# A recommendation tower: fourteen tables looked up by matmul instead of eleven, twelve gathered instead of fifteen

## The diff under test

`RESIDENT` goes from 11 to 14, so that there are seven full pairs; twelve tables are gathered, in three groups of four. `emb` has columns for all four tiles, and gathers no longer wait for transposes. The buffers of the stage behind the lookups are laid over the raw tables' buffer. The last pair's two tables are packed by ScalarE and VectorE, one each.

```diff
--- before.py
+++ after.py
@@ -23,20 +23,20 @@
 TILES = BATCH // P
 
 
-RESIDENT = 11
+RESIDENT = 14
 GATHERED = TABLES - RESIDENT
 
 FIRST_SLOT = 1 + RESIDENT
 
 KNOWN_FIRST = 7
 
-GROUPS = [(0, 4), (4, 4), (8, 4), (12, 3)]
+GROUPS = [(0, 4), (4, 4), (8, 4)]
 NG = len(GROUPS)
 T_BANKS = 3
 
 
 BESIDE_LAYER1 = [(1, 2), (1,), (1,), ()]
-BESIDE_LAYER2 = [(3,), (2, 3), (2, 3), ()]
+BESIDE_LAYER2 = [(), (2,), (2,), ()]
 BEHIND_LAYER2 = [(), (), (), ()]
 
 
@@ -50,7 +50,7 @@
 AHEAD = 3
 HINT_AT = 1
 
-ON_ACT = [(5,), (2, 4), (0,), (0,), (0,), ()]
+ON_ACT = [(5,), (2, 4), (0,), (0,), (0,), (0,), (0,)]
 
 
 
@@ -108,7 +108,7 @@
 
         ids_sb = sb("ids_sb", [P, ids.shape[1]], I32)
         col_sb = ids_sb[:, TILES * GATHERED:].bitcast(F32)
-        emb = sb("emb", [P, 2 * GATHERED, D])
+        emb = sb("emb", [P, TILES * GATHERED, D])
         ident = sb("ident", [P, P])
         table = sb("table", [P, RAW_PAIRS, 2 * most * D])
         high = sb("high", [P, SPLIT_PAIRS, 2 * most * D], F32R)
@@ -121,14 +121,20 @@
         apart = sb("apart", [P, 2, BATCH], I16)
         known = sb("known", [D, 1 + RESIDENT, BATCH])
         xT = sb("xT", [D, MATMULS, QUADS, SLOT_PITCH])
-        inter_s = sb("inter_s", [P, SLOTS * (ROW_PITCH + 1) + 1])
-        pairs_s = sb("pairs_s", [P, K_TILES, K_PAIRS])
-        pairs = sb("pairs", [P, K_TILES, P])
         w_sb = sb("w_sb", [P, W_END])
         w1_sum = sb("w1_sum", [P, HID1])
-        h1 = sb("h1", [P, HID1 // P, P])
-        h2 = sb("h2", [P, HID2 // P, P])
         table_load = sb("table_load", [1, 2])
+
+
+
+        after_tables = table[:].rearrange("p b n -> p (b n)")
+        sizes = (SLOTS * (ROW_PITCH + 1) + 1, K_TILES * K_PAIRS, K_TILES * P, HID1, HID2)
+        begins = [sum(sizes[:i]) for i in range(len(sizes) + 1)]
+        inter_s, pairs_s, pairs, h1, h2 = [after_tables[:, begins[i]:begins[i + 1]] for i in range(len(sizes))]
+        pairs_s = pairs_s.rearrange("s (k i) -> s k i", k=K_TILES)
+        pairs = pairs.rearrange("i (k s) -> i k s", k=K_TILES)
+        h1 = h1.rearrange("i (n s) -> i n s", s=P)
+        h2 = h2.rearrange("i (n s) -> i n s", s=P)
         y_row = sb("y_row", [1, BATCH])
 
 
@@ -145,7 +151,7 @@
         t_bank = [bank[3], bank[4], bank[5]]
         id_bank = l1_bank
 
-        look_banks = [l1_bank, half_bank, l1_bank, half_bank, l1_bank, [y_bank]]
+        look_banks = [l1_bank, half_bank, l1_bank, half_bank, l1_bank, half_bank, l1_bank]
 
         s_ids = sem("s_ids")
         s_warm = sem("s_warm")
@@ -162,7 +168,7 @@
         s_table = {b: sem(f"s_table{b}") for b in range(2, len(PAIRS))}
         s_dense = sem("s_dense")
         s_w = sem("s_w")
-        s_gather = [[sem(f"s_gather{i}_{g}") for g in range(NG)] for i in range(2)]
+        s_gather = [[sem(f"s_gather{t}_{g}") for g in range(NG)] for t in range(TILES)]
         s_first = sem("s_first")
         s_zero = sem("s_zero")
         s_ident = sem("s_ident")
@@ -262,7 +268,7 @@
 
         def rows(t, c):
 
-            return emb[:, t % 2 * GATHERED + c, :]
+            return emb[:, t * GATHERED + c, :]
 
         def w1_pairs(k):
             return w_sb[0:K_PAIRS, W1P + k * HID1:W1P + (k + 1) * HID1]
@@ -307,15 +313,12 @@
 
             for t in range(TILES):
                 for g, (first, n) in enumerate(GROUPS):
-                    if t >= 2:
-
-                        pool.wait_ge(s_tr, NG * (t - 2) + g + 1)
                     for c in range(first, first + n):
                         i = t * GATHERED + c
                         nc.gpsimd.indirect_dma_start(
                             out=rows(t, c), out_offset=None, in_=gathered[c],
                             in_offset=bass.IndirectOffsetOnAxis(ap=ids_sb[:, i:i + 1], axis=0),
-                        ).then_inc(s_gather[t % 2][g], 16)
+                        ).then_inc(s_gather[t][g], 16)
 
         @block.tensor
         def _(pe):
@@ -393,7 +396,7 @@
                 for g in some:
                     if g >= T_BANKS:
                         pe.wait_ge(s_pack[g - T_BANKS], t + 1)
-                    pe.wait_ge(s_gather[t % 2][g], 16 * (t // 2 + 1) * GROUPS[g][1])
+                    pe.wait_ge(s_gather[t][g], 16 * GROUPS[g][1])
                     turn(t, g)
 
             def products():
@@ -462,6 +465,7 @@
                     samples = bass.ds(done * P, P)
                     with nc.tensor.If(p == 1):
 
+                        pe.wait_ge(s_known, RESIDENT - 1)
                         pe.wait_ge(s_kept_last, 1)
                     with nc.tensor.Else():
                         result(done)
@@ -478,9 +482,9 @@
                         look_up(b)
 
                     pe.wait_ge(s_dense, 16)
-                    pe.wait_ge(s_known, RESIDENT - 1)
+                    pe.wait_ge(s_known, RESIDENT - 2)
                     pe.wait_ge(s_w1_sum, 1)
-                    pe.wait_ge(s_pack[3], 1)
+                    pe.wait_ge(s_pack[0], 1)
                     turn_later(1, (0,))
                     nc.tensor.br("pe_done")
                 with nc.body("pe_layers", parent=here, valid_engines=[PE]):
@@ -504,14 +508,11 @@
                             mm = layer1(n, w1_pairs(k), pairs[0:K_PAIRS, k, :], k == K_TILES - 1)
                         if n % 2:
                             mm.then_inc(s_l1, 1)
-                    with nc.tensor.If(p == 1):
-                        turn_later(1, (3,))
+                    with nc.tensor.If(p == 2):
+                        turn_later(2, (2,))
                     with nc.tensor.Else():
-                        with nc.tensor.If(p == 2):
-                            turn_later(2, (2, 3))
-                        with nc.tensor.Else():
-                            with nc.tensor.If(p == 3):
-                                turn_later(3, (2, 3))
+                        with nc.tensor.If(p == 3):
+                            turn_later(3, (2,))
                     for half in range(2):
                         pe.wait_ge((s_h1_act, s_h1_dve)[half], p)
                         for m in range(HID2 // P):
@@ -710,15 +711,19 @@
             for b in range(len(PAIRS) - 2):
                 keep(b)
                 upper_parts(b + 2)
-                pack_first(b)
+                if b < NG:
+                    pack_first(b)
                 for k in ON_ACT[b + 2]:
                     make_mask(b + 2, k)
             act.wait_ge(s_dense, 16)
-            act.wait_ge(s_known, 8)
-            nc.scalar.copy(*pack_known(0, 0, 9))
-            keep(4)
             act.wait_ge(s_known, 10)
-            nc.scalar.copy(*pack_known(0, 9, 2)).then_inc(s_ready, 1)
+            nc.scalar.copy(*pack_known(0, 0, 11))
+            keep(5)
+            act.wait_ge(s_known, 12)
+            nc.scalar.copy(*pack_known(0, 11, 2))
+            act.wait_ge(s_used, first_step[-1])
+            nc.scalar.copy(*pack_looked(RESIDENT - 2)).then_inc(s_ready, 1)
+            nc.scalar.copy(*keep_looked(RESIDENT - 2)).then_inc(s_known, 1)
 
             for t in range(TILES):
                 more = t + 1 < TILES
```

## What the kernel has to compute

```python
e = stack([tbl_f[ids[:, f]] for f in range(26)], axis=1)        # 512 x 26 x 128
combined = concatenate((dense[:, None, :], e), axis=1)          # 512 x 27 x 128
inter = einsum('bfd,bgd->bfg', combined, combined)[:, iu, ju]   # 351 pairs
h = concatenate([dense, inter, dense], axis=1)                  # 512 x 607
h = maximum(h @ W_top1 + b_top1, 0)                             # 512
h = maximum(h @ W_top2 + b_top2, 0)                             # 256
y = h @ W_top3                                                  # 1
```

## The kernel as it stood

| what | value |
|---|---|
| time, median of 3 runs | 105.31 us (104.97 to 106.49) |
| span of the profiled execution | 131.5 us |
| TensorE matmuls busy | 100.8 us, 77% |
| VectorE busy | 65.1 us, 50% |
| ScalarE busy | 53.9 us, 41% |
| GpSimd busy | 66.2 us, 50% |
| chain of waits | TensorE 76%, issue 21% |
| indirect gathers | 60, 1,093 ns mean |
| mean granted TensorE clock | 0.883 |

### One profiled run, no edit

How to read it: one execution, slowest core, us unless ns; L and a number is a source line. 1 busy time by engine, 2 the same in 40 slices (tenths; PEclk the granted TensorE clock), 3 DMA queues, 4 the chain that set the end, 5 groups by cost and what they waited for, 6 DMA issues and landing times.

```text
span 131.5 us, 3431 instructions
## 1 busy us (share of the span) xinstructions
PE 100.8 (77%) x1510; PEld 84.7 (64%) x1510; DVE 65.1 (50%) x111; ACT 53.9 (41%) x82; POOL 66.2 (50%) x66
## 2 busy tenths in 40 slices
PE   6999599999999999821112189962179999999994
PEld 6778377888888888511101178941067898899791
DVE  2699969899899978300000007330015454641511
ACT  4496999593976704000000003900102660571311
POOL 3878888888788878777777102778500000000000
PEclk9999999999999999995555558997557999999999
DMA  3899999996111112122122000212100000000000
GB/s 63 259 295 420 379 401 429 389 382 251 51 42 40 45 45 60 40 60 59 41 60 56 24 0 0 57 42 60 47 12 0 0 0 0 0 0 0 0 0 1
DMA packets 4093, 13.51 MB, mean 103 GB/s; under 512 B 1331, under 2 KB 1333, under 8 KB 3574
## 3 DMA queue, kind: packets, MB, share of 16 engines
q1 hardware_dynamic: 2162, 9.48, 19.6%
q0 software_dynamic: 1920, 3.94, 10.8%
q10 hardware_dynamic: 4, 0.00, 0.0%
HBM read 13.42 MB, written 0.00 MB: 102 GB/s over the span
## 4 chain that ended last, share of the span: by engine, by line
PE 76%; issue 21%; ACT 1%; DVE 0%
PE bank L373 16%; PE bank L410 13%; PE prod L404 12%; PE prod L373 11%; PE bank L520 6%; PE bank L382 5%; PE bank L323 4%; PE prod L429 3%; PE bank L327 3%; PE bank L443 2%; PE bank L436 1%; ACT pairs L733 1%; PE bank L417 0%; PE prod L417 0%; DVE h L634 0%
## 5 line engine op out<-in xcount | busy, mean ns | idle before, releaser
L315 POOL DMA_INDIRECT emb<-in_tbl,ids_sb x60 | 65.6, 1093 | 27.6 <-issue 17.7
L404 PE MATMUL prod<-xT 128*27 128x27 f32 x1024 | 16.2, 208 | 24.6 <-issue 24.6
L540 DVE TENSOR_SCALAR mask<-ids_h,ids_sb 128x1024 fp32r<-128x1024 int16 (+1 forms) x46 | 30.5, 701 | 4.0 <-issue 1.7
L404 PEld LDWEIGHTS prod<-xT 128*27 128x27 f32 x1024 | 13.5, 120 | 27.5 <-issue 27.0
L612 DVE STREAM_TRANSPOSE inter_s<-prod 128x288 f32<-128x288 f32 (+1 forms) x8 | 4.6, 612 | 31.1 <-PE prod L404 31.1
L373 PE MATMUL bank<-mask,high 128*128 128x512 f32 x46 | 15.2, 394 | 0.0
L373 PE MATMUL bank<-mask,low 128*128 128x512 f32 x46 | 15.0, 390 | 0.0
L730 ACT COPY pairs_s<-inter_s 128x117 f32<-128x117 f32 x8 | 2.3, 292 | 29.0 <-DVE inter_s L612 27.7
L410 PE MATMUL bank<-pairs,w_sb 117*128 117x128 f32 x96 | 11.8, 279 | 0.4
L410 PEld LDWEIGHTS bank<-pairs,w_sb 117*128 117x128 f32 x96 | 11.0, 192 | 1.1 <-ACT pairs L733 1.0
L549 DVE TENSOR_TENSOR low<-table,high 128x1024 fp32r<-128x1024 f32 (+1 forms) x9 | 11.7, 1305 | 0.1
(11 more groups left out here) (55 smaller groups left out, 108.8 us busy)
## 6 DMA issues: line engine op xcount, KB each, us to landing
table<-in_resident SPq DMA_DIRECT2D x2, 1024.0 KB, 12.3
w_sb<-in_weights SPq DMA_DIRECT2D x1, 1792.0 KB
table<-in_resident SPq DMA_DIRECT2D x1, 1280.0 KB
table<-in_resident SPq DMA_DIRECT2D x4, 256.0 KB
table<-in_resident SPq DMA_DIRECT2D x2, 512.0 KB
emb<-in_tbl,ids_sb POOLq DMA_INDIRECT x60
ids_h<-in_other_ids SPq DMA_DIRECT2D x1, 896.0 KB
table<-in_resident SPq DMA_DIRECT2D x1, 640.0 KB
```

Of the source, the lines that this page charges most:

```text
L315: nc.gpsimd.indirect_dma_start(out=rows(t, c), out_offset=None, in_=gathered[c], in_offset=bass.IndirectOffsetOnAxis(ap=ids_sb[:, i:i + 1] ...
L404: mm = nc.tensor.matmul(prod[SLOT_PITCH * q:SLOT_PITCH * q + SLOTS, i, 0:SLOTS], x, x, start=True, stop=True)
L540: nc.vector.tensor_scalar(made(step)[:, 0:n, :], ids_h[:, 2 * b:2 * b + n, :], col_sb[:, row:row + 1], None, ALU.is_equal).then_inc(s_mask, 1)
```

## Expected

The prediction took TensorE to bound the kernel in the lookup stage. It summed 105.3 + 13.6 (matmuls) - 1.3 (transposes) - 2 (gather time returned) = 115.6 us, range 112.5 to 118.3, chance of slower 0.94.

## On the chip

The edit cost 8.7% of the run time.

| | kernel before | changed kernel |
|---|---|---|
| time, median | 105.35 us (4 runs) | 114.35 us (4 runs, 114.27 to 114.52) |
| ratio | | 1.087, 95% interval 1.083 to 1.091 |
| span of the profiled execution | 131.5 us | 112.5 us |
| chain of waits, TensorE / issue | 76% / 21% | 94% / 3% |
| indirect gathers | 60 | 48 |

The change makes the kernel 9.0 us slower. The changed kernel's profiled execution took 114.27 us with a span of 112.5, so 1.8 us lie outside the span; the other kernels of this study show the same 1.8.

What follows compares the result with a forecast made beforehand.

Steps and rivals of the forecast that it cites:

- 60 matmuls more in a stage where TensorE runs back to back: Lookup stage: three more tables looked up add 60 matmuls on TensorE before the first products, about 13.6 us more.
- Twelve transposes fewer: TensorE, four tiles: 12 of 60 transposes go, three a tile, taking off 1.3 us.
- Most of the crawl in the profile isn't in the timed runs: First two product sets: 31.4 us of slow running beside gathers in the profile, nearly all absent from timed runs.
- The last gathers land late, and that wait goes: Third tile: waiting for late gathers, ending near 86 us, is plausible; with 48 gathers and no waits this goes.
- Some 2 us come back: Time of the gathers: half of 5.2 us at most is returned, some 2 us likely.
- 5.2 us that it couldn't account for: Timed runs over 100.1 us: at most 5.2 us are crawl, a wait for late gathers, or fixed cost outside the span.
- The strongest rival: Timed runs crawl by 10 us or more; removing 10.5 us gives 107.1 us; chances: faster 0.03, within 2% 0.03.

## Afterwards

### Why the prediction was right, and which step missed

The time, 114.35 us, fell in the predicted range (112.5 to 118.3), 1.25 us below the 115.6 given as likeliest, and the kernel was slower as forecast. The kernel became slower because the three tables looked up in place of being gathered put 60 matmuls, 13.6 us, into a stage that TensorE already filled back to back; 1.3 us of transposes and 3.4 us of stalls in the loop came back. Not every step of the prediction held.

**Main cause: 60 matmuls more in a stage where TensorE runs back to back. Right, in mechanism and size.** The prediction took 13.6 us for them, from 60 like them that took 13.64. In the changed kernel the last lookup pairs take 13.58 us more, back to back at the full clock. With sixty extra matmuls and no other change the kernel before went from 105.1 to 117.6 us, and its lookups took 13.60 us more.

**Twelve transposes fewer, 1.3 us. Right.** Beside layer 2 of a tile, four transposes took 0.44 us where seven had taken 0.77: 0.33 us for the three that are gone. Each of the four tiles has three fewer, which is 1.3 us.

**Most of the crawl in the profile isn't in the timed runs. Right.** The crawl is the slow run of a tile's 128 small products, called a set here, beside gathers. The profile of the kernel before showed 31.4 us of it in the first two sets. In a kernel with the same gathers and the same time (105.2 us), 4.65 us were there, in three sets. The stalls differ: 0.45 to 1.9 us between a few products in that profile, 0.07 to 0.09 us between 13 or 30 in the other kernel. That they have one cause isn't shown.

**The last gathers land late, and that wait goes. Wrong.** The prediction called it plausible that tiles wait for their last gathers, and gave this wait as the source of what comes back. With columns for all tiles and no gather waiting for a transpose, the kernel took 105.29 us, as before. With nothing at all reading the last thirty gathers it took 105.16. There was no such wait to remove. What the gathers cost is the crawl itself: a set of products that takes 2.27 us alone took 3.7 to 4.1 us beside gathers. With the last thirty gathers not issued it vanished, and the time fell to 100.8 us.

**Some 2 us come back. Undersized: it was 3.4.** The prediction took this from 5.2 us that it couldn't account for, and named crawl as one of three things they could be, but in its sum only the wait had a reason to go. That the range still held the time is in part luck: the 2 us stood for a wait that didn't exist, and were near what came back for another reason. Before, three sets crawl and lose 4.65 us. In the changed kernel the lookups end 13 us later and there are twelve gathers fewer, so the gathers are nearly over when the loop starts: only the first set crawls (3.48 us, 1.21 too many). 4.65 - 1.21 = 3.44 us. The 5.2 us that the prediction left open were 1.8 us outside the span, as in every run, and crawl. The crawl, 4.65 us, was larger than the 3.4 us that then remain, since the 100.1 us worked out for a span without it was itself 1.2 us too long: with the late gathers not issued the span was mostly 98.7 to 99.0 us.

The sum with measured terms is 13.6 - 1.3 - 3.4 = +8.9 us, against 9.0 measured. The strongest rival, that the timed runs crawl by 10 us or more and the change wins it all back, didn't hold: 4.65 us of crawl was all that there was to win, and 13.6 was the price.

The kernel before with sixty matmuls added (117.6 us) is 3.2 us slower than the change, though its loop starts at nearly the same time (68.5 and 67.9 us). The change's transposes account for 1.3 us of that. The rest is crawl: the second set of products still ran beside gathers there (3.97 us) and did not in the changed kernel (2.27), and the first took 3.88 us against 3.48, 2.1 us together. So of the 3.4 us that come back, some 1.3 come from the later start and some 2.1 from the twelve gathers fewer.

### What to carry to other kernels

Work moved from an engine that is off the critical path to one that is busy end to end was paid in full here: nobody waited for the gathers of three tables in each tile, gathers that were fewer, and nearly over when the loop began, gave back 3.4 us of crawl, and their replacement cost TensorE 13.6 us. Before paying to take an engine's work away, leave that work out of the old kernel: here leaving out the thirty gathers of the last two tiles took 4.3 us off, little beside the 13.6. When a profiled execution is much longer than the timed runs, its stalls may be there in other executions and much smaller: find them again in a kernel whose span and time agree before putting a price on them.

### What the runs showed of the hardware that was not expected

In these runs dense streams of small matmuls slowed down beside indirect gathers issued by GpSimd, and streams of large ones didn't. A set of 128 products (27 columns each, 256 matmul records) takes 2.27 us alone and 3.68 to 4.07 beside gathers, at the same full clock, in a pattern of 1.24 us that matches the 1.25 us between gathers. Lookups of 512 columns took 0.227 us each with gathers beside them (9.07 us for 40 in the changed kernel, and 9.07 with its later gathers left out), and layer 1 took 2.94 us for its 24 matmuls of 128 columns with and without.

Plain DMAs from SyncE into the same columns at 133 GB/s left a set at 2.34 us, where gathers at 53 GB/s cost 1.4 us. The Trainium skill, in "SBUF — State Buffer", section "Who interferes with whom", says that DMA never contends with a compute engine; for plain DMAs the run with them agrees, at 100.9 us with them and 100.8 without. The same section of the Trainium skill says that PE (TensorE) never waits on anyone. The sets beside gathers, 3.7 us against 2.27, do not bear that out if it is taken for more than the SBUF ports.

Left open, and not tried: whether TensorE is held up by GpSimd's own work on a gather or by the way its queue is served. The profile of the kernel before has one hint. GpSimd's last gather before its long pause is recorded from 71.75 to 72.69 us, but the chain of waits still has these stalls of TensorE, the last of which ends at 76.09:

```profile
73.47 1.89 issue
...
75.62 0.47 issue
```

So in that execution the stalls outlasted GpSimd's recorded work by 3.4 us, and in the second set by 2.1. They outlasted the DMA traffic as well, which the profile shows at 73.4 to 74.0 us and then no more. Whether the small gaps of the other executions do the same isn't shown.
